# One key eviction of VectorE moved ahead of an inverse of softmax sums in an attention loop

### Which function is being tuned?

```python
# x: 128 batches x 32 queries x 256; ctx: 128 x 257 keys x 256; 16 heads of 16
Q = split(layernorm(x) @ Wq + bq)
K = split(ctx @ Wk + bk)
V = split(ctx @ Wv + bv)
scores = einsum('bhqd,bhkd->bhqk', Q, K) / sqrt(16)
attn = softmax(where(mask, scores, -inf), axis=-1)
x = x + (einsum('bhqk,bhkd->bhqd', attn, V) merged) @ Wo + bo
```

### Which lines change?

In DVE's program for a step, the eviction of key unit 0 of step `n + 1` stands in front of the first inverse of batch 1, and no longer behind it. The mask of the last group still follows both.

```diff
             dve_v(dve, n, par, 1)
             dve_mask_max(dve, n, 1, (2,))
-            dve_inv(dve, n, 1, 0)
             if k_next:
                 dve_k(dve, n + 1)
+            dve_inv(dve, n, 1, 0)
             dve_mask_max(dve, n, 1, (3,))
             dve_inv(dve, n, 1, 1)
```

### What does the profiler show before the change?

One profiled execution on the slowest core, in us unless ns is written; L12 is line 12 of the kernel. 1 busy time (PEld: TensorE's weight loads), 2 busy tenths in 40 slices (PEclk: granted clock), 3 DMA queues, 4 the chain that ended last, 5 costly groups with the idle time before them and its releaser, 6 DMA issues. The chain is left out here.

```text
span 1598.6 us, 46738 instructions
## 1 busy us (share of the span) xinstructions
PE 1531.4 (96%) x15440; PEld 1325.7 (83%) x15440; DVE 1107.7 (69%) x3822; ACT 817.5 (51%) x2005; POOL 728.3 (46%) x729
## 2 busy tenths in 40 slices
PE   6899999999999999999699897979999999999998
PEld 5788888888888888888488686868888888888887
DVE  7477777777777777777598794497555555565555
ACT  4666666766667666666377504632233333333332
POOL 2266666666666666666311453232332323333332
PEclk9999999999999999999799898999999999999999
DMA  5221111111111112110100001000000000000003
GB/s 178 72 57 43 56 46 52 54 43 56 54 45 54 44 54 56 43 54 30 50 1 1 1 2 31 11 10 1 20 10 20 10 10 10 10 20 10 0 0 105
DMA packets 38991, 56.93 MB, mean 36 GB/s; under 512 B 5728, under 2 KB 20064, under 8 KB 38944
## 3 DMA queue, kind: packets, MB, share of 16 engines
q1 hardware_dynamic: 37136, 54.88, 11.5%
q10 hardware_dynamic: 1808, 1.45, 0.3%
HBM read 50.02 MB, written 6.29 MB: 35 GB/s over the span
## 5 line engine op out<-in xcount | busy, mean ns | idle before, releaser
L629 ACT ACTIVATE at_prob<-at_prob,at_least 128x257 f32<-128x257 f32 x512 | 257.0, 503 | 167.2 <-DVE at_least L731 167.2
L1500 POOL TENSOR_TENSOR ex_h_lo<-ex_h,ex_h_hi 128x512 fp32r<-128x512 f32 x128 | 168.7, 1318 | 380.1 <-ACT ex_h_hi L1432 380.1
L668 POOL TENSOR_TENSOR at_prob<-at_prob,at_inv 128x514 f32<-128x514 f32 x256 | 264.5, 1044 | 113.4 <-DVE at_inv L739 113.3
L1566 DVE SCALAR_TENSOR_TENSOR g_x_tok<-ex_yp,e_weight,g_x_tok 128x256 f32 (+1 forms) x512 | 211.8, 477 | 103.5 <-PE ex_yp L82 103.3
L662 POOL TENSOR_TENSOR c_ctx_lo<-c_ctx_raw,c_ctx_hi 128x1028 fp32r<-128x1028 f32 x63 | 151.1, 2399 | 133.3 <-ACT c_ctx_hi L621 133.3
L731 DVE CUSTOM_DVE_ANT_0 at_prob<-at_sc,c_mask_add 128x257 f32<-128x257 f32 x512 | 198.7, 422 | 0.0
L1432 ACT ACTIVATE ex_h_hi<-ex_h 128x512 fp32r<-128x512 f32 x128 | 80.8, 632 | 189.5 <-DVE ex_h L1559 189.5
L80 PE MATMUL at_pj<-c_wh,c_ctx_hi 128*128 128x256 f32 x512 | 163.1, 319 | 0.0
L80 PE MATMUL ex_yp<-ex_w_hi,ex_h_hi 128*128 128x256 f32 x544 | 154.4, 284 | 3.6 <-issue 2.7
L82 PE MATMUL ex_yp<-ex_w_lo,ex_h_hi 128*128 128x256 f32 x544 | 154.0, 283 | 0.0
L81 PE MATMUL ex_yp<-ex_w_hi,ex_h_lo 128*128 128x256 f32 x544 | 154.0, 283 | 0.0
(11 more groups left out here) (249 smaller groups left out, 3924.4 us busy)
## 6 DMA issues: line engine op xcount, KB each, us to landing
c_ctx_raw<-in_ctxT SPq DMA_DIRECT2D x64, 514.0 KB, 3.9
e_w_raw<-in_w_exp SPq DMA_DIRECT2D x17, 384.0 KB, 3.0
g_x_tok<-in_x SPq DMA_DIRECT2D x8, 512.0 KB, 10.7
out<-g_x_tok SPq DMA_DIRECT2D x8, 512.0 KB, 2.9
vw<-f_vw_sb SPq DMA_DIRECT2D x32, 64.0 KB, 1.7
at_vw<-vw SPq DMA_DIRECT2D x128, 16.0 KB, 1.6
rec_conv<-in_W_in SPq DMA_DIRECT2D x2, 512.0 KB, 4.2
r_w_out<-in_W_out SPq DMA_DIRECT2D x1, 512.0 KB, 3.9
```

The costliest lines, as they stand in the source:

```text
L629: nc.scalar.activation(prob[:, b, g, :], prob[:, b, g, :], ACT.Exp, bias=least[b][:, g:g + 1], scale=-1.0, accum_out=total[b][:, g:g + 1]) ...
L668: nc.gpsimd.tensor_tensor(prob[:, b, 2 * h:2 * h + 2, :], prob[:, b, 2 * h:2 * h + 2, :], inv[b][:, 2 * h:2 * h + 2].unsqueeze(2).to_broad ...
L1500: nc.gpsimd.tensor_tensor(h_lo[slot][:, :], h[ipar][:, :], h_hi[slot][:, :].bitcast(F32), ALU.subtract).then_inc(S["h_lo_ready"], 1)
L1566: last = nc.vector.scalar_tensor_tensor(out=xt, in0=yp[ipar][:, t, :], scalar=c["weight"][:, bass.ds(ti, 1), bass.ds(e, 1)].rearrange("p a ...
```

### What were the times without the change?

| | before |
|---|---|
| time, median of three | 1598.49 us (1596.61 to 1598.88) |
| profiled execution: own time, span | 1600.35 us, 1598.6 us |
| PE busy | 1531.4 us (96%) |
| DVE busy | 1107.7 us (69%) |
| ACT busy | 817.5 us (51%) |
| POOL busy | 728.3 us (46%) |

### Faster or slower?

New time over old: 0.996, so close to no change.

The changed kernel took 1591.57 us in the median (1590.48 to 1593.55), the kernel before 1598.57 us beside it: a ratio of 0.996, 95% interval 0.9947 to 0.9973, or about 7 us less.

A forecast was written before the change was run, and what follows sets the result against it. The prediction took TensorE as the path in even steps and VectorE's chain from the last mask as the end of odd ones; 1598.5 - 2.6 + 1.3 = 1597.2 us, range 1592.5 to 1601.5 us.

The forecast's parts named there:

- Even steps: At key unit 3 in even steps, TensorE's stall of about 0.08 us goes: 32 x 0.08 us give 2.6 us.
- Odd steps, what sets the end: At the odd step's end, TensorE waits some 0.25 us for GpSimd's probabilities, so VectorE's last mask, exponential, inverse and multiplication decide.
- Odd steps, the size and the sign: From eviction to last mask in odd steps, 0.65 to 0.73 us against 0.64: mask 0.04 us later, 1.3 us lost.
- A rival of the prediction: In odd steps, GpSimd's delayed first multiplication makes it late for the second by 0.15 us, 4.8 us lost, about 1600.7 us.

### Why was the prediction wrong?

The main cause: in odd steps, whose end VectorE's chain sets, the last mask of the step starts 0.18 us earlier, because the register work behind two waits of the eviction no longer stands between the inverse and the eviction. Each odd step of the loop became 0.175 us shorter, 30 x 0.175 = 5.3 us. The rest, 30 x 0.083 = 2.5 us, is a stall of TensorE that went in even steps, in front of key unit 3, which needs the bank that the eviction empties. Together that is 7.7 us (7.75 us in the trace of the loop); the timed medians fell by 7.0 us (by the ratio, 4.3 to 8.5 us), from 1598.57 us to 1591.57 us.

- Even steps: the prediction took TensorE's stall of 0.08 us in front of key unit 3 from one matmul that showed 0.36 instead of 0.28 us, and put 2.6 us on it. This was right in mechanism and size: even steps went from 11.555 to 11.472 us, and kept 11.554 us when the new order was put into the odd steps alone.
- Odd steps, what sets the end: it said that TensorE waits there for GpSimd's probabilities, so that VectorE's last mask decides and the stall does not. Right: with the new order and a copy that nothing reads put in front of the last mask, the eviction stayed early and only the mask moved back; the odd steps' gain fell from 0.175 to 0.067 us, close to the 0.075 us by which the mask was still earlier.
- Odd steps, the size and the sign: this is the step that failed. The prediction made the new distance from the eviction's start to the mask out of pieces found elsewhere, 0.41 to 0.49 us for the eviction and 0.24 us from an inverse to a mask, 0.65 to 0.73 us together against 0.64 us before, and let the mask come 0.04 us later (the middle of its own pieces is 0.05 us), 1.3 us lost. In the new place the inverse starts 0.40 us behind the eviction and the mask 0.08 us behind the inverse, 0.48 us together, and the mask comes 0.18 us earlier, 5.3 us won. The 0.24 us were read in front of the mask of a batch's first group, which has three waits in the program; the last mask has one. And the 0.23 us behind the inverse in the old order were put down to the inverse; most of them belonged to what follows it. Two register instructions (57 and 45 ns) make the eviction's wait values from the loop counter, and there they started only behind the inverse, which had waited for ScalarE's sums.
- What shows that it is the register work: in the steps outside the loop, where counts are constants, the old order has 0.08 us from the inverse to the eviction and 0.81 to 0.82 us from the third mask to the fourth, as against 0.23 and 1.01 us in the loop, while the new order has 0.83 us in both. With the two waits moved ahead of the inverse and the eviction left behind it, the gap in the loop fell to 0.08 us too, and the kernel took 1595.82 us against 1599.85 us beside it.
- How the 0.18 us divide: the gap in front of the eviction makes up 0.15 us. The few hundredths that are left lie in front of the inverse (0.37 us behind the third mask in the loop, 0.35 us with constant counts) and of the last mask (0.41 us behind the eviction, 0.39 us). That is read from the timelines; no kernel was made that takes these two away. The kernel with the waits moved does not divide the gain: its masks stood 0.92 us apart because its inverse came 0.08 us later, and it did so with constant counts too.
- A rival of the prediction, that GpSimd's first multiplication of batch 1, delayed by the later inverse, would hold up the second, did not come true. The first starts 0.37 us later and ends 0.14 us before the second one starts, and the second starts 0.24 us behind its inverse in both kernels.

The Trainium skill, on the page "Advanced Engine Details and Errata", section "Sequencer Loop", says that the sequencer pushes engine instructions into a queue and runs control instructions itself, and that other engine instructions can be read and queued meanwhile. The trace agrees as far as it goes: the register work at 412.6 us ran while VectorE was at the copy that began at 412.42 us. The Trainium skill's page "VectorE: DVE Perf Modes", section "Rules for kernel authors", advises fewer operations rather than fewer semaphores in a chain. With constant counts the trace agrees, as the eviction with its two waits starts 0.08 us behind the inverse. In the loop no operation was added or taken away, and where the eviction's two waits stood was worth 0.15 us of the chain in each step, so for waits with values from registers, behind a short operation, the measurement differs from that advice.

### What carries over to other kernels?

The gap behind a short operation need not be that operation's cost: look at what the next instruction needs before it can issue, and compare loop steps with steps that have constant counts. In this loop two waits with values from registers cost nothing when they stood behind a 0.69 us copy, and 0.15 us when they stood behind a short inverse that had itself waited; so in a chain like this, try such waits behind a long operation and ahead of a wait that blocks. Look at the neighbours afterwards: the waits moved alone gave back 0.08 us in front of the inverse. A duration from start to start holds only for the neighbours it was read from.

### What did the runs show that was not expected?

VectorE's sequencer did register work while two larger operations, the copy and the third mask, were still to end before the instruction that needed it (412.6 us for an eviction at 413.38 us), so the same 57 and 45 ns cost nothing in one order and 0.15 us in the other. Where counts are constants the two orders are worth the same within 0.02 us. Neighbouring operations whose waits are met also overlap: the inverse began 0.09 us before the eviction in front of it had ended (413.77 against 413.38 + 0.48 = 413.86 us), and a copy of 128x96 elements, 0.19 us long, delayed the next mask by only 0.11 us.
